# Stages behind a scan with channels on partitions, scores in 32-row groups, raw fp32 experts and 15 filling products

**Profiler page.** How to read it: one execution, slowest core, us unless ns; L and a number is a source line. 1 busy time by engine, 2 the same in 40 slices (tenths; PEclk the granted TensorE clock), 3 DMA queues, 4 the chain that set the end, 5 groups by cost and what they waited for, 6 DMA issues and landing times.

```text
span 143.6 us, 1849 instructions; the slowest of 8 cores (137.9 to 143.7 us)
## 1 busy us (share of the span) xinstructions
PE 109.8 (76%) x596; PEld 90.6 (63%) x596; DVE 112.9 (79%) x217; ACT 65.8 (46%) x155; POOL 78.1 (54%) x83
## 2 busy tenths in 40 slices
PE   0999900799956988855795884979999784799992
PEld 0668300589836875534683664759899662799992
DVE  0287999959999699998999789995653569988461
ACT  3438910746657966821081579296423101024330
POOL 8406974016897956777385775999633049300000
PEclk9999985555796899999999998555557999699999
DMA  5999999200000000000079910000000000000001
GB/s 128 245 247 326 355 329 355 84 0 2 0 2 5 0 0 2 0 0 0 5 263 388 298 55 5 0 0 2 0 0 0 0 5 0 0 0 0 0 0 37
DMA packets 2904, 11.26 MB, mean 78 GB/s; under 512 B 456, under 2 KB 968, under 8 KB 2512
## 3 DMA queue, kind: packets, MB, share of 16 engines
q1 hardware_dynamic: 2464, 10.70, 23.0%
q10 hardware_dynamic: 432, 0.47, 1.4%
HBM read 11.03 MB, written 0.13 MB: 78 GB/s over the span
## 4 chain that ended last, share of the span: by engine, by line
DVE 38%; PE 36%; issue 8%; POOL 7%; DMA 6%; ACT 2%; SPq 1%; DVEq 0%; POOLq 0%
PE ps L1237 7%; DVE arena L764 7%; DMA row<-in_rows 6%; PE ps L1309 5%; PE ps L1226 5%; PE ps L1127 4%; DVE w_hi L1031 3%; PE ps L1313 3%; DVE xh L680 3%; PE ps L1292 2%; DVE sp L715 2%; DVE arena L965 2%; DVE w_hi L1037 2%; DVE zh L937 2%; DVE sp_m L711 2%
## 5 line engine op out<-in xcount | busy, mean ns | idle before, releaser
L511 ACT ACTIVATE arena<-dt_sb,negA 128x255 f32<-128x255 f32 x32 | 14.4, 498 | 16.2 <-DVE arena L764 9.3
L369 POOL TENSOR_TENSOR pb<-arena,csb 128x256 f32<-128x256 f32 x16 | 14.2, 888 | 13.8 <-DVE arena L764 10.7
L764 DVE TENSOR_TENSOR_SCAN arena<-arena,ps 128x512 f32<-128x512 f32 x16 | 19.0, 1203 | 3.0 <-PE ps L1127 3.0
L441 POOL TENSOR_TENSOR w_lo<-arena,w_hi 128x352 fp32r<-128x352 f32 x20 | 18.5, 954 | 2.7 <-ACT w_hi L658 2.5
L1061 PE MATMUL ps<-cst 128*128 128x256 f32 x48 | 13.2, 425 | 0.0
L1127 PE MATMUL ps<-diag,duT 128*128 128x128 f32 x64 | 12.2, 353 | 0.0
L1127 PEld LDWEIGHTS ps<-diag,duT 128*128 128x128 f32 x64 | 11.7, 261 | 0.8
L1140 PE MATMUL ps<-pb,cst 128*128 128x256 f32 x32 | 10.8, 428 | 0.7 <-POOL pb L369 0.7
L1237 PEld LDWEIGHTS ps<-vst,diag 128*128 128x128 f32 x64 | 11.2, 265 | 0.2 <-issue 0.2
L1237 PE MATMUL ps<-vst,diag 128*128 128x68 f32 x64 | 11.3, 344 | 0.0
L1061 PEld LDWEIGHTS ps<-cst 128*128 128x128 f32 x48 | 9.9, 213 | 1.7 <-issue 0.2
(11 more groups left out here) (225 smaller groups left out, 293.7 us busy)
## 6 DMA issues: line engine op xcount, KB each, us to landing
arena<-in_w SPq DMA_DIRECT2D x2, 1760.0 KB, 9.7
w2s<-in_w SPq DMA_DIRECT2D x1, 1792.0 KB, 19.2
arena<-in_w_gu SPq DMA_DIRECT2D x3, 512.0 KB, 10.0
arena<-in_w_dn SPq DMA_DIRECT2D x1, 768.0 KB, 14.5
kv_bias<-in_kvb SPq DMA_DIRECT2D x1, 640.0 KB, 11.8
wq<-in_w_q SPq DMA_DIRECT2D x1, 384.0 KB, 15.1
row<-in_rows SPq DMA_DIRECT2D x1, 342.0 KB, 8.7
st_in<-in_start SPq DMA_DIRECT2D x1, 286.5 KB, 3.1
```

The source lines that it names most:

```text
L369: g.tensor_tensor(pb[:, n % 3], hb[:, n % 3, :, L - OWN:], c, ALU.mult).then_inc(sem["p"], 1)
L441: g.tensor_tensor(w13_lo[:, k, e, :], w13s[:, k, e, :], w13_hi[:, k, e, :].bitcast(F32), ALU.subtract).then_inc(sem["w13_lo"], 1)
L511: a.activation(dA[:, n % 3, e, 1:L], dt_sb[:, e, 1:L], ACT.Exp, scale=negA[:, e, n:n + 1]).then_inc(sem["dA"], 1)
L764: v.tensor_tensor_scan(flat(hb[:, n % 3]), flat(dA[:, n % 3]), ps[:, DBU[n % 3], :], 0.0, ALU.mult, ALU.add).then_inc(sem["h"], 1)
```

**Starting point.**

| | before |
|---|---|
| median of 3 runs, us | 151.35 (150.5 to 151.69) |
| span of the profiled execution, slowest core, us | 143.6 (cores: 137.9 to 143.7) |
| busy, share of the span: PE, PEld | 76%, 63% |
| busy: VectorE (DVE), ScalarE (ACT), GpSimd (POOL) | 79%, 46%, 54% |
| loaded, MB | 11.03 |

**Computes.**

```python
x = x + tanh(g_xattn[0]) * mamba(ctx, layernorm(x))    # selective scan, 256 channels x 16 states x 256 steps
x = x + tanh(g_ffn[0]) * ffn(layernorm(x))             # 256 -> 768 -> 256, weights rounded to fp8
x = x + tanh(g_xattn[1]) * attention(layernorm(x), ctx)
x = x + tanh(g_ffn[1]) * moe(layernorm(x))

def ffn(x):            # wq = w.astype(float8_e4m3fn)
    return ((silu((x @ gate) * gs) * ((x @ up) * us)) @ down) * ds
def attention(x, y):   # 16 heads of 16; 240 main keys and 16 others, softmax over each by itself
    q = ln((x @ Wq + bq).reshape(b, s, H, HD), qn_w, qn_b)
    k, v = ...         # k normed by head as well; other weights for the last 16 keys
    ctx = softmax(q k / 4) v + softmax(q k_dca / 4) v_dca
    return ctx @ Wo + bo
def moe(x):            # 8 experts of 176, the best 2 of sigmoid(logits) + bias; 2 shared ones
    return sum_e gate[t, e] * (silu(x @ W1[e]) * (x @ W3[e])) @ W2[e] + shared
```

**Modification.**

- Behind the scan all activations stay with channels on partitions. A layer norm is a centring product with constant matrices, a square on ScalarE, a mean product, and exp(-0.5 ln v) on ScalarE; the first three FFN gate and up products use the unscaled input and are scaled from PSUM.
- The FFN weights are rounded in place as fp32, all nine pieces between the scan's steps; the FFN's, the query's and the experts' products are raw fp32.
- Keys are made with channels on partitions during the scan. Scores are raw fp32 products of 32 rows (a pair of heads, of which one is masked), 4 row groups after one another in the instruction stream, each in a PSUM bank of its own. They are computed once with queries on partitions for the maxima, and again, with the negated maxima in rows that the mask leaves free, with keys on partitions; ScalarE takes the exponential of the second. Value and sum products have 32 output columns at 4 column positions.
- Expert weights are used as loaded. Their layer norm's factor is applied behind the product (in the Tanh's scale and in the gates). All loads are issued at the start; `kvb` (0.66 MB) and `rows` (0.35 MB) are replaced by `two` and `cons`.
- Old `keep_up` products (256 columns of identity with no reader) go; 15 new ones stand at new places.

```diff
+            def centred(src, dst, ready, done, first):
+                pe.wait_ge(sem[ready], 1)
+                pe.matmul(ps[:, dst[0], 0:P], cA, src[:, 0, :], start=first, stop=False)
+                pe.matmul(ps[:, dst[1], 0:P], cNJ, src[:, 0, :], start=first, stop=False)
+                pe.wait_ge(sem[ready], 2)
+                pe.matmul(ps[:, dst[0], 0:P], cNJ, src[:, 1, :], start=False, stop=True).then_inc(sem[done], 1)
+                pe.matmul(ps[:, dst[1], 0:P], cA, src[:, 1, :], start=False, stop=True).then_inc(sem[done], 1)
...
+                def scores(k):
+                    pe.wait_ge(sem["qT"], k + 1)
+                    for par in range(2):
+                        for i in range(RG):
+                            r = slice(32 * i, 32 * i + 32)
+                            mm = pe.matmul(ps[:, RG * k + i, par * L:par * L + L], qT[r, k, :], kT[r, par, k, :], start=True, stop=True)
...
+                def maxima_turned(k):
...
+                        pe.matmul(to, cPar[par], qT[:, k, :], start=True, stop=False)
+                        mm = pe.matmul(to, mxf[:, k, par, :], ident, start=False, stop=True)
...
+                def turned(k):
+                    pe.wait_ge(sem["q2"], k + 1)
...
+                                mm = pe.matmul(ps[:, RG * k + i, c:c + P], kT[r, 2 + par, k, t * P:t * P + P], q2[r, k, par, :], start=True, stop=True)
...
+                def weighed(s):
+                    k, i0 = s // 2, 2 * (s % 2)
+                    pe.wait_ge(sem["prob"], RG * k + i0 + 2)
+                    for c0, w in ((0, vst), (P, cOP)):
+                        for t in range(T2):
+                            for j in range(4):
...
+                                mm = pe.matmul(ps[32 * j:32 * j + 32, PVB[s], c0:c0 + P], lhsT, probT[:, k, i, par, t, :], start=(t == 0), stop=(t == T2 - 1), tile_position=(0, 32 * j))
...
                 scores(0)
+                keep_up(2 * RG - 1, 4)
                 scores(1)
...
+                maxima_turned(0)
+                turned(0)
+                maxima_turned(1)
+                turned(1)
+                weighed(0)
+                weighed(1)
...
-                    pe.wait_ge(sem["w13_lo"], GROUPS + g + 1)
-                    if g == 0:
-                        pe.wait_ge(sem["b_hi"], 1)
                     for k in range(K2):
-                        for w in (w13_hi, w13_lo):
-                            pe.matmul(ps[:, GB[g % NG], 0:2 * INTER], bs[:, k, 0, :], w[:, k, g, :], start=(k == 0 and w is w13_hi), stop=False)
...
-                        mm = pe.matmul(ps[:, GB[g % NG], 0:2 * INTER], bs[:, k, 1, :], w13_hi[:, k, g, :], start=False, stop=(k == K2 - 1))
+                        mm = pe.matmul(ps[:, GB[g % NG], 0:2 * INTER], bT[:, k, :], w13s[:, k, g, :], start=(k == 0), stop=(k == K2 - 1))
...
-                place = {2: (at(1), at(2)), 3: (at(3), at(4)), 8: (at(15.1) + 0.01, T["y"] + 1.2), 7: (T["ffn"] + 3.9, T["ffn"] + 4.1)}
+                place = {2: (at(1), at(2)), 3: (at(3), at(4)), 7: (at(9), at(10)), 8: (at(12), at(13))}
```

More of the change, by code:

```diff
@@ L57 @@
 C_N = C_SEL + NS
+K_A, K_CM, K_BD, K_ME, K_MO, K_OP = 0, P, 2 * P, 3 * P, 4 * P, 5 * P
+K_NJ = K_OP + T2 * 2 * HD
+K_J, K_EJ, K_LN, K_QK, K_E11, K_KW = (K_NJ + i for i in range(1, 7))
+K_QW = K_KW + 12
+K_QB, K_BQ, K_BO, K_DS, K_RB = K_QW + 1, K_QW + 2, K_QW + 4, K_QW + 6, K_QW + 8
+K_TR = K_RB + E
+K_N = K_TR + E * E
+W_IND, W_K, W_VM, W_VD, W_N = 0, L, L + D, L + 2 * D, L + 3 * D
 GU_N, DN_N = MF * K2 * 2 * P, MF * D
@@ L70 @@
 MAGS = 4
[L73 to L81, removed]
+RAW = 3
 BATCHES = [(0, 4), (4, 8), (8, 12), (12, MM)]
 SEMS = """xi cv0 conv ctanh u wc dt_pre bt_ps c_ps bt c_hi c_lo cb cb_sb
- zstat zvar zrstd zhat ztanh zg sp_abs sp_t sp_ln sp_0 sp_1 dt du duT_ps duT diag scaled_v scaled_g dbu dA h p ud yacc yz yT x1
+ zstat zvar zrstd zhat zexp zone zrec zg sp_abs sp_t sp_ln sp_0 sp_1 dt du duT_ps duT diag scaled_v scaled_g dbu dA h p ud yacc
  const act_const pool_const zeros setup small scaled
[L88 to L93, removed]
+ k_ps kraw kc ksq kvar kln krstd khat v_ps vst wqc_ps wqc bq_ps bqr
+ q_abs q_mag q_sum q_out q_sum_v q_out_v
+ yz x1 x1c x1s sq1 var1 ln1 r1 xn gu gur g_tanh g_a h_ff down
+ x2 x2b x2c x2s sq2 var2 ln2 std q_ps qsq qv qln rq qh qT kT
+ s_ps mx mxT q2 sT prob pv rec ctx wo_ps
+ x3 x3c bT sq3 var3 lv r3 r_half r_gate lg lg_tanh r_step gates h13 m_tanh m_a hg hT_ps hT y2 xo stored""".split()
+LOADS = ["start", "small", "dtw", "xz", "xo", "keys", "wkv", "wkvd", "two", "cons", "wq", "wgu0", "wgu1", "wgu2", "wdn", "wo", "wgate", "w13a", "w13b", "w2"]
 def together(*parts):
@@ L104, in together, with build @@
             steps.remove(step)
-T = dict(
-    conv=6, u=9, dt=12, softplus=13, du=18, scan=20, d=1.3,
-)
+T = dict(conv=6, u=9, dt=12, softplus=13, du=18, scan=20, d=1.3)
 T["y"] = T["scan"] + 16 * T["d"]
[L112 to L120, removed]
+def build(nc, start, small_c, dtw, xz, xo_in, keysT, w_kv, w_kvd, two, cons, w_q, w_gu, w_dn, w_o, w_gate, w13, w2, out):
     with ExitStack() as es:
@@ L149, in build @@
[L149 to L165, removed]
@@ L189, in build @@
         tg = sb("tg", [P, 4])
[L190 to L199, removed]
+        dstg = sb("dstg", [P, K2])
+        gbo = sb("gbo", [P, K2])
+        qwb = sb("qwb", [P, 2])
+        mhalf = sb("mhalf", [P, 2])
+        halftg = sb("halftg", [P, 1])
+        xT = sb("xT", [P, K2, P])
         zst = sb("zst", [P, 2, 6])
@@ new lines, in build @@
+        bqr = sb("bqr", [P, D])
+        x1 = sb("x1", [P, K2, P])
+        xs = sb("xs", [P, K2, P])
+        sq = sb("sq", [P, K2, P])
+        lnv = sb("lnv", [P, P])
+        rr = sb("rr", [P, P])
+        xn = sb("xn", [P, K2, P])
+        dA_room, hb_room = (t_[:, :, :, :].rearrange("p a e l -> p (a e l)") for t_ in (dA, hb))
+        fth, fa = (dA_room[:, i * MF * P:(i + 1) * MF * P].rearrange("p (m c) -> p m c", m=MF) for i in range(2))
+        fh = hb_room[:, 0:MF * P].rearrange("p (m c) -> p m c", m=MF)
@@ L309, in build, with _ @@
         DBU = (0, 1, 3)
-        YB, YT = 2, 4
-        KV = 6
-        DBANK = 4
-        KTB = (DBANK, 0)
-        GU = (4, 5, 0, 1, 2, 3)
-        SPAIR = ((0, 1), (6, 7))
-        TPB = (4, 5)
-        CTB, WOB = (0, 1), 5
-        PV = (2, 3)
-        GB = (2, 3, 4, 5, 1)
+        YB = 2
+        KB, KC = 6, 7
+        X1C = 6, 7
+        VAR1 = 2
+        GU = 0, 1, 3, 4, 5, 6
+        DN = 7, 2
+        X2C = 0, 1
+        QB = 3, 4
+        VAR2 = 5
+        QV = 6, 5
+        PVB = 0, 1, 4, 5
+        WOB = 2, 3
+        X3C = 0, 1
+        LG, YOUT = 3, 2
+        GB = 4, 5, 6, 7, 3
+        HTB = 0, 1
         @block.sync
-        def _(sp):
+        def _(s):
             def gate_up(i):
@@ L382, in diagonals @@
                     g.wait_ge(sem["bt"], 2)
+                    loaded(g, "small")
                     step = DIAG[1] - DIAG[0]
@@ L447, in rounded, with gate_of_z @@
+            def gate_of_z():
+                yield T["scan"] + T["d"] * 9
+                g.wait_ge(sem["zexp"], 1)
+                g.tensor_scalar(zt[:, :, :], zt[:, :, :], 1.0, None, ALU.add).then_inc(sem["zone"], 1)
+                yield T["scan"] + T["d"] * 13.5
+                g.wait_ge(sem["zrec"], 1)
+                g.tensor_tensor(zg[:, :, :], zh[:, :, :], zt[:, :, :], ALU.mult).then_inc(sem["zg"], 1)
             def rounded():
@@ L561, in turned @@
-                def turned(g):
-                    if g >= 2:
-                        a.wait_ge(sem["pv"], g - 1)
-                    for b in range(2):
-                        if (g, b) not in TURN_V:
-                            a.wait_ge(sem["pT_ps"], 2 * g + 1 + b)
-                            a.activation(probT[:, g % 2, b].rearrange("p a t q -> p (a t q)"), ps[:, TPB[b], :], ACT.Copy).then_inc(sem["pT"], 1)
-                for g in range(HGS):
-                    yield T["attn"] + 16 + 4 * g
-                    exponentials(g)
-                    if g < 2:
-                        turned(g)
@@ L652, in experts @@
-            def experts():
-                yield T["attn"] + 3.1
-                a.wait_ge(sem["down"], 1)
-                for i, (k, g) in enumerate(HI_A):
-                    yield T["attn"] + (3.1 if i < 2 else 7 if i < 4 else 10)
-                    loaded(a, ("w13a", "w13b")[k])
-                    a.activation(w13_hi[:, k, g, :], w13s[:, k, g, :], ACT.Copy).then_inc(sem["w13_hi_a"], 1)
-            together(main(), rounded(), gate_of_z(), constants(), keys(), experts())
+                yield T["scan"] + T["d"] * 1.2
@@ new lines, in keys @@
+                yield T["scan"] + T["d"] * 15.5
+                a.wait_ge(sem["v_ps"], 1)
+                a.wait_ge(sem["zeros"], 2)
+                a.activation(vst[:, :, :, 0:HD], ps[:, KB, :].rearrange("p (t h c) -> p t h c", t=T2, h=H), ACT.Copy).then_inc(sem["vst"], 1)
+                a.wait_ge(sem["v_ps"], 2)
```

(200 more changed lines are left out.)

909 lines of the change are left out of this document (312 added, 597 removed).

**Estimate beforehand.** The prediction took a chain of short steps behind the scan, and VectorE within the scan, to bound the kernel. Its terms summed to 20.1 us less, 131.2, plus 0.8 for the lower clock: 132 us, range 125 to 142.

**After the run.** The edit saved 5.2% of the run time.

| | before | after |
|---|---|---|
| median, us | 150.93 (4 runs, 149.6 to 151.69) | 142.98 (4 runs, 142.15 to 144.87) |
| ratio, 95% interval | | 0.9476 (0.9356 to 0.9595) |
| span of the profiled execution, slowest core, us | 143.6 | 141.0 |
| spans of its eight cores, us | 137.9 to 143.7 | 136.9 to 141.1 |
| busy: PE, DVE, ACT, POOL | 76%, 79%, 46%, 54% | 80%, 59%, 39%, 33% |

The account below looks back on a forecast made before the run.

Parts of the forecast that it names:

- the FFN stage, "about 11.5 us with its waits: 6.6 less": From the last scan product to the FFN result: 18.1 us before, predicted about 11.5 with waits, 6.6 less.
- 0.8 for TensorE at the lower clock: Allowance on the whole kernel's time: 0.8 us added to 131.2 because TensorE would run at the lower clock.
- The scan, "3.5 more": Scan, VectorE busy: four more rounding steps and products for keys and gate, less four key steps; 3.5 us more.
- Attention, "about 15.7, so 11.5 less": Turned queries to attention result: two score passes, maxima, turned scores, exponentials and weighting; about 15.7 us against 27.2, 11.5 less.
- The supposed overlap of the small products: In attention: 112 small products run four at a time, 7.4 us against 29.5 in a row.
- The queries, "7.5: 2.6 less": FFN result to turned queries: query norm without POOL's power and stacking, 7.5 us against 10.1, 2.6 less.
- the experts, "2.9 less": Behind attention: the splitting ahead of the experts goes, 4.8 us less; raw products take about 1.9 more; 2.9 less.
- The prediction's way to a slower kernel: Attention's small products in a row at half clock: attention some 60 us, kernel about 176 (full clock 148); slower: 0.04.
- The rival that the filling products hold the clock up: From a follow-up forecast: without the 15 filling products TensorE falls to 1.2 GHz, kernel 146 us or more; no chance given.

**Why the prediction was wrong.**

The prediction said 132 us (125 to 142), a gain of about 19 us; the kernel took 142.98, a gain of 8. The direction was right, the size and the range were not.

**The main cause of the outcome.** The gain comes from attention (7.9 us less on the slowest core) and the step to the experts (3.9 less). What kept it small is one placement and the clock that fell on it: six products of the value projection stand in TensorE's stream ahead of the scan's last sums. On the slowest core GpSimd's last product with C was ready at 65.8 us and added only at 74.8, while VectorE waited 9.96 us. With these products moved between the scan's steps, into PSUM banks of their own, and nothing else changed, the kernel took 135.43 instead of 142.98 us. With them left out altogether the FFN result came only 0.4 us earlier still on the mean of the cores, so it was where they stood that cost the time, not their work.

**The step that failed: the FFN stage, "about 11.5 us with its waits: 6.6 less".** It took 22.3 us from the last product with C, 4.2 more than the 18.1 of before: 10.8 us off, the largest miss by far. The sum priced the stage's own products and forgot to walk TensorE's stream from the scan into it. The code shows it: the value products wait for the keys' result of step 14, and the sums lag three steps behind the scan. With the value products gone from there the stage took 13.0 to 13.8 us on the eight cores, 1.5 to 2.3 over the estimate.

**The term "0.8 for TensorE at the lower clock".** It was too small, and its place was wrong. On the slowest core TensorE had been busy for 1.14 of 3.5 us, waiting for VectorE, and ran the next 13 us at a granted clock of 0.50 (1.2 GHz): the six value products took 6.6 us, and the sums, four centring products and two filling products behind them 6.5 more. In the kernel whose only change was the order of attention's products, one core ran the same six at whole clock in 3.6 us, and its FFN stage took 17.6 us against 20.7 to 21.5 on the seven others. So the clock cost 3 to 4 us there, and the place some 4 by itself. From 79 us on the clock was whole. The Trainium skill, TensorE: Matmul & The Clock Gate, section HAM oscillation — how this bites in real kernels, describes waits for data that leave the products behind them a low clock. The slowest core agrees, with 0.96 in the idle stretch and 0.50 behind it; the one core with the whole clock had waited as well, 2.7 us, so a wait alone does not settle it here.

**The scan, "3.5 more".** It was 5.1 more between the two slowest cores (65.8 against 60.7), but 3.9 on the mean of eight (65.2 against 61.2): the term was nearly right, and the rest is which core is slowest. The reciprocal for the gate (1.74 us for 256 columns) was not priced by itself.

**Attention, "about 15.7, so 11.5 less".** It took 19.3, so 7.9 less. The supposed overlap of the small products was real: 8 products of 32 rows and 256 columns took 1.15 us where five whole ones took 2.32, so 3.2 times as fast as in a row and not 4 times. All 112 took 9.2 us, not the 7.4 of the sum. The Trainium skill, TensorEngine Tiling (Array Packing), Key Properties, says tiles can run in parallel; the trace agrees. What was mis-sized besides is the end of the stage: four rounds of weighting, reciprocal (0.96 us for 128 columns), product and output, one after another at 3.2 us. With all weighting products ahead of the outputs attention took 16.35 us and the kernel 140.18.

**The queries, "7.5: 2.6 less", and the experts, "2.9 less".** The queries took 8.7 us, so 1.4 less; from the attention result to the end it was 2.5 less and not 2.9. Both are small misses.

**The rivals' prices.** The prediction's way to a slower kernel, the small products one after another, did not happen. Its two times were also added up wrong: by its own terms, 7.4 us against 29.5, the kernel would take 154 us at whole clock and not 148, and 184 at half clock and not 176.

**The total, and luck in it.** The stages above add up to 2.5 us less on the slowest core, the medians say 8. The rest is in the executions of before. Time less span is 1.7 to 2.3 us in both kernels (3.0 and 3.1 in two executions of before), so nothing grew outside the span. The recorded trace of before has a slowest core of 143.7 us at a mean clock of 0.845; in 13 of the 14 executions beside the experiments its slowest core took 147.3 to 150.0 us at 0.81 to 0.83, while those of the changed kernel took 140.3 to 143.0 at 0.85 to 0.89. In which stage those cores lost the time is not traced. Attention is the likely one, which is argued and not shown: in the two traced executions of before it took 27.1 to 27.2 us on five cores, with the clock near half, and 21.7 to 23.5 on the others, while after it took 19.25 on all eight. So of attention's gain some 2.5 us is the shorter work and 5.5, on the cores with the low clock, the clock.

The prediction subtracted changes of a 143.7 us span from a median of 151.35. On the span's own scale it said 124.4, and the span was 141.1: 16.7 us off, of which the longer times of before's other executions hid some 5.5. For the same reason it is luck that the kernel with the value products between the scan's steps and all weighting ahead of the outputs took 132.95 us, near the forecast. Its slowest span was 131.6, 7.2 over 124.4, and each stage was still above its estimate: the scan 67.7 against 64.2, the FFN 13.8 against 11.5, the queries 8.7 against 7.5, attention 16.35 against 15.7.

The rival that the filling products hold the clock up for a large gain is out: without them the kernel took 143.57 us.

**What to carry to other kernels.**

Price a new order of an in-order engine's stream, not only its work: for each product that is put beside a chain, ask what stands behind it in the same stream and when that becomes ready. Six products that cost about half a microsecond between the steps of a scan cost 7.5 us more ahead of its last sums, about half of it because the clock was low there. Where a producer on another engine (here a 0.96 us reciprocal) feeds a consumer, issue all independent work of the later rounds before the first consumer. Take the base of a sum and its terms from the same execution. And compare cores: where they differ by the clock in one stage, a rewrite of that stage can gain more on the slowest core than its work says.

**What the runs showed of the hardware.**

- A reciprocal is dear on VectorE. 128 columns from PSUM took 0.96 us where a product of 128 columns took 0.29, and 256 columns from SBUF took 1.74:

```profile
L707 DVE RECIPROCAL raw_gu<-ps 128x128 f32<-128x128 f32 x4 | 3.8, 955 | 5.1 <-PE ps L1023 5.1
...
L709 DVE TENSOR_TENSOR ctx<-ps,raw_gu 128x128 f32<-128x128 f32 x4 | 1.2, 291 | 0.1
...
L793 DVE RECIPROCAL zt<-zt 128x256 f32<-128x256 f32 x1 | 1.7, 1739 | 0.0
```

- At the same low clock a product of 256 columns took 1.15 us where products of 128 rows and of 2 rows alternated and 0.85 us among products of 128 rows. The Trainium skill, TensorEngine Tiling (Array Packing), Key Properties, says that a change of tiling mode drains the engine. Whether this alternation is such a change, and whether that makes the 0.3 us, no run shows:

```profile
68.82 1.15 PE ps L1142 x2
...
73.12 0.85 PE ps L921 x2
```

- Products of 32 rows in four row groups, or of 32 output columns at four column positions, ran side by side in plain fp32. A product has two records: 8 products of 256 columns took 1.15 us, and 16 of 128 columns 1.13 to 1.17, where whole ones at 0.23 us each would take 3.7 in a row.
- The granted clock of one stretch differs between cores of one execution. With attention's weighting products put ahead and nothing else changed, it was 1.00 on one core over the six value products, which took 3.6 us, and near 0.50 on the seven others, where they took 6.2 to 6.6. That core's span was 130.7 us against 134.7 to 138.8.
